# A two-layer graph network: layer 2 walks the nodes from the last block to the first, gathers without bounds checks

### Which function is being tuned?

```python
def reference(x, src, dst, edge_attr_16, ...):
    h = maximum(layernorm(x), 0)
    x = x + L0(h, (src, dst), edge_attr_16)      # GATv2 attention: gathers xl[src], xr[dst], softmax per dst,
                                                 # segment sum, batch norm, gelu
    h = maximum(layernorm(x), 0)
    x = x + L1(h, (src, dst))
    return x

def L1(x, edge_index):                            # graph convolution with self loops
    row, col = concat([src, arange(N)]), concat([dst, arange(N)])
    deg = segment_sum(ones, col); dis = rsqrt(deg)
    msgs = (x @ W)[row] * (dis[row] * dis[col])[:, None]
    return segment_sum(msgs, col) + b
```

### What does the change do?

Layer 2 takes the edges in the reversed order that layer 1 uses, and the banks from the last (rows `(BANKS - 1) * BANK` on) to the first; the step tables, the rows of seeds, x1 rows, stores and the scale columns are turned round to match. The partial bank (its last tiles lie past N) now comes first, and the tables run over 784 node tiles instead of 782; the number of batches stays 148. Independently of that, all gathers (L584, L593, L1272) carry no bounds check, and the scatter (L426) takes its bound from a register that is loaded once instead of from a constant.

```diff
+            last_row = pool.value_load(last_node[0:1, 0:1], min_val=0, max_val=N - 1)
             for j in range(BLOCKS):
...
                     pool.indirect_dma_start(
                         agg, bass.IndirectOffsetOnAxis(ap=row_i[:, a:a + 1].bitcast(U32), axis=0),
-                        rec[:, a, 0:ROW], None, bounds_check=N - 1, oob_is_err=False).then_inc(stored[j % 2], 16)
+                        rec[:, a, 0:ROW], None, bounds_check=last_row, oob_is_err=False).then_inc(stored[j % 2], 16)
...
                                     xg[s][:, a:a + D], None, x,
                                     bass.IndirectOffsetOnAxis(ap=idx_stage[s][:, i:i + 1].bitcast(U32), axis=0),
-                                    bounds_check=N - 1, oob_is_err=False).then_inc(gathered[s], 16)
+                                    bounds_check=None).then_inc(gathered[s], 16)
...
-                    dve.tensor_copy(last_tile, last_i)
+                    dve.tensor_scalar(last_tile, last_i, -1.0, float(LAST_BLOCK), ALU.mult, ALU.add)
...
-                    dve.tensor_scalar(step_base[:, :], at_j[:, 0:STEP_COLS], float(P), None, ALU.mult)
+                    dve.tensor_scalar(step_base[:, :], at_j[:, 0:STEP_COLS], -float(P), float(LAST_BLOCK * P), ALU.mult, ALU.add)
...
-                    dve.tensor_scalar(po, steps_i, TILES_BANK - 1, None, ALU.bitwise_and)
+                    dve.tensor_scalar(po, steps_i, TILES_BANK - 1, TILES_BANK - 1, ALU.bitwise_and, ALU.bitwise_xor)
...
+        def first_row(b):
+            return (BANKS - 1 - b) * BANK
...
                 def bank_rows(table, b):
-                    return table[b * BANK:(b + 1) * BANK, :].rearrange("(t p) c -> p t c", p=P)
+                    r = first_row(b)
+                    return table[r:r + BANK, :].rearrange("(t p) c -> p t c", p=P)
...
-                        sp.wait_ge(out_stored[b % XS_RING], 16 * (b // XS_RING))
+                        sp.wait_ge(out_stored[b % XS_RING], 16 * (b // XS_RING + (b % XS_RING == 0)))
...
                             msgs[:, i * D:(i + 1) * D], None, vt,
                             bass.IndirectOffsetOnAxis(ap=src_e[:, i:i + 1].bitcast(U32), axis=0),
-                            bounds_check=N - 1, oob_is_err=False).then_inc(msg_in[g % MSG_RING], 16)
+                            bounds_check=None).then_inc(msg_in[g % MSG_RING], 16)
...
-                        n = b * TILES_BANK + t
+                        n = (BANKS - 1 - b) * TILES_BANK + t
...
-    ends = np.concatenate([np.ascontiguousarray(inputs["dst"]), np.full(pad, N, np.int32)])
-    starts = np.concatenate([np.ascontiguousarray(inputs["src"]), np.zeros(pad, np.int32)])
-    arrays["src_cols"] = np.ascontiguousarray(starts.reshape(ET, P).T)
-    arrays["dst_rows"] = ends.reshape(ET, P)
+    arrays["src_cols"] = np.ascontiguousarray(arrays["src"].reshape(ET, P).T)
+    arrays["dst_rows"] = np.ascontiguousarray(arrays["dst"][1:1 + EP].reshape(ET, P))
```

More of the change, by code:

```diff
@@ L57 @@
 NTILES = -(-N // P)
+TILES_BANK = 8
+BANK = TILES_BANK * P
+BANKS = -(-N // BANK)
+NP = BANKS * BANK
+LAST_BLOCK = BANKS * TILES_BANK - 1
 BATCH = 8
 OH_RING = 4
-BATCHES = -(-(ET + NTILES) // (BATCH * OH_RING)) * OH_RING
+BATCHES = -(-(ET + BANKS * TILES_BANK) // (BATCH * OH_RING)) * OH_RING
 LAG = OH_RING - 1
@@ L65 @@
 assert BATCHES % OH_RING == 0 and TURNS % OH_RING == 0 and TURNS * BATCH <= STEPS
[L66 to L69, removed]
 ACC = 7
@@ L146, in build @@
         blocks_needed = sb("blocks_needed", [1, CHUNKS], I32)
+        last_node = sb("last_node", [1, 1], I32)
         att_b = sb("att_b", [P, D])
@@ L265, in _ @@
                 pool.memset(chunk_first[:, 0:1], N - CHUNK).then_inc(chunks_known, 1)
+                pool.iota(last_node[:, :], pattern=[[0, 1]], base=N - 1, channel_multiplier=0).then_inc(chunks_known, 1)
                 pool.iota(row_n, pattern=[[1, ET]], base=0, channel_multiplier=0).then_inc(chunks_known, 1)
@@ L274, in _ @@
                 pool.wait_ge(ident_zero, 2)
+                pool.wait_ge(chunks_known, 8)
             @block.vector
@@ L291, in _ @@
                 dve.wait_ge(edges_in, 96)
-                dve.wait_ge(chunks_known, 7)
+                dve.wait_ge(chunks_known, 8)
                 dve.tensor_tensor(same, dst_i[:, :], prev_i[:, :], ALU.is_equal)
@@ L595, in _ @@
                         bass.IndirectOffsetOnAxis(ap=step_i[:, c:c + 1].bitcast(U32), axis=0),
-                        bounds_check=ET - 1, oob_is_err=False).then_inc(step_rows_in, 16)
+                        bounds_check=None).then_inc(step_rows_in, 16)
                 pool.wait_ge(step_rows_in, 16 * STEP_COLS)
@@ L894, in step_tables @@
                     dve.drain()
-                    dve.tensor_scalar(step_base[:, :], at_j[:, 0:STEP_COLS], float(P), None, ALU.mult)
+                    dve.tensor_scalar(step_base[:, :], at_j[:, 0:STEP_COLS], -float(P), float(LAST_BLOCK * P), ALU.mult, ALU.add)
                     dve.tensor_scalar(at_j[:, ASK:ASK + 1], at_j[:, ASK:ASK + 1], -1.0, None, ALU.add)
                     dve.drain()
-                    dve.tensor_scalar(whole_j[:, 0:STEP_COLS], at_j[:, 0:STEP_COLS], float(NTILES - 1), None, ALU.min)
+                    dve.tensor_scalar(whole_j[:, 0:STEP_COLS], at_j[:, 0:STEP_COLS], float(LAST_BLOCK), None, ALU.min)
                     dve.tensor_copy(whole_j[:, STEP_COLS:ASK + 1], at_j[:, STEP_COLS:ASK + 1])
@@ L1242, in store @@
                     sp.wait_ge(added, sp.value_load(done_tab[0:1, b:b + 1], min_val=1, max_val=TURNS))
-                    whole = min(TILES_BANK, (N - b * BANK) // P)
-                    rest = min(N - b * BANK, BANK) - whole * P
-                    sp.dma_start(out[b * BANK:b * BANK + whole * P, :].rearrange("(t p) c -> p t c", p=P),
+                    r = first_row(b)
+                    whole = min(TILES_BANK, (N - r) // P)
+                    rest = min(N - r, BANK) - whole * P
+                    sp.dma_start(out[r:r + whole * P, :].rearrange("(t p) c -> p t c", p=P),
                                  t3(x1_of(b), D)[:, 0:whole, :]).then_inc(out_stored[b % XS_RING], 16)
                     if rest:
-                        sp.dma_start(out[b * BANK + whole * P:N, :],
+                        sp.dma_start(out[r + whole * P:N, :],
                                      x1_of(b)[0:rest, whole * D:(whole + 1) * D]).then_inc(out_stored[b % XS_RING], 16)
@@ L1259, in _ @@
                 for s in range(XS_RING):
-                    sp.wait_ge(out_stored[s], 16 * (len(range(s, BANKS, XS_RING)) + (s == (BANKS - 1) % XS_RING)))
+                    sp.wait_ge(out_stored[s], 16 * (len(range(s, BANKS, XS_RING)) + (s == 0)))
             @block.gpsimd
```

### What did one profiled run look like?

One profiled execution on the slowest core, in us unless ns is written; L12 is line 12 of the kernel. 1 busy time (PEld: TensorE's weight loads), 2 busy tenths in 40 slices (PEclk: granted clock), 3 DMA queues, 4 the chain that ended last, 5 costly groups with the idle time before them and its releaser, 6 DMA issues. The chain is left out here.

```text
span 2313.7 us, 34739 instructions
## 1 busy us (share of the span) xinstructions
PE 1406.6 (61%) x7037; PEld 1099.7 (48%) x7039; DVE 1581.8 (68%) x4551; ACT 1129.8 (49%) x2952; POOL 1654.5 (72%) x1592
## 2 busy tenths in 40 slices
PE   1331625344251625444488888888535789999998
PEld 1220514233140423233345555554335689999998
DVE  5547676674857667585699999998543566666766
ACT  1442626354351626343399999999201234444444
POOL 6777777777777777777777777777377777777500
PEclk9665867667585867666677777888655555555555
DMA  6431413233241423121367777775453467788875
GB/s 89 98 84 44 122 35 103 74 92 83 55 121 26 121 53 103 46 64 25 99 206 222 235 228 218 227 224 160 150 89 67 103 135 161 169 181 188 177 169 116
DMA packets 445814, 287.07 MB, mean 124 GB/s; under 512 B 363298, under 2 KB 394384, under 8 KB 445682
## 3 DMA queue, kind: packets, MB, share of 16 engines
q1 hardware_dynamic: 388455, 237.18, 37.5%
q0 software_dynamic: 50496, 48.42, 10.3%
q10 hardware_dynamic: 6730, 0.21, 0.7%
HBM read 172.85 MB, written 116.72 MB: 125 GB/s over the span
## 5 line engine op out<-in xcount | busy, mean ns | idle before, releaser
L584 POOL DMA_INDIRECT work<-in_x,idx_stage x784 | 809.9, 1033 | 250.0 <-issue 238.6
L1345 PE MATMUL ps<-rec,work 128*128 x2368 | 525.1, 423 | 101.0 <-POOLq L1268 64.8
L1345 PEld LDWEIGHTS ps<-rec,work 128*128 128x128 f32 x2368 | 511.5, 331 | 115.3 <-issue 114.3
L426 POOL DMA_INDIRECT agg<-rec,row_i x392 | 441.7, 1127 | 119.4 <-issue 118.8
L1272 POOL DMA_INDIRECT rec<-vt,edge_tab x392 | 390.9, 997 | 120.1 <-issue 113.2
L737 PE MATMUL ps<-ident,work 128*128 128x128 f32 x392 | 85.0, 383 | 464.7 <-ACT work L625 464.6
L625 ACT ACTIVATE work<-work,small 128x64 f32<-128x64 f32 x784 | 265.8, 426 | 125.5 <-DVE small L850 125.5
L737 PEld LDWEIGHTS ps<-ident,work 128*128 128x128 f32 x392 | 65.2, 196 | 476.3 <-ACT work L625 476.3
L1295 ACT ACTIVATE ps<-ps,rec 128x64 f32<-128x64 f32 x784 | 168.2, 303 | 240.4 <-PE ps L1345 238.4
L1376 DVE TENSOR_TENSOR work<-ps,norm_x 128x1024 f32<-128x1024 f32 x152 | 185.8, 1222 | 126.8 <-PE ps L1345 117.4
L675 ACT ACTIVATE work<-work,nw 128x64 f32<-128x64 f32 x735 | 248.3, 427 | 0.6 <-DVEq L1052 0.6
(11 more groups left out here) (218 smaller groups left out, 2189.2 us busy)
## 6 DMA issues: line engine op xcount, KB each, us to landing
work<-in_x SPq DMA_DIRECT2D x98, 512.0 KB, 4.3
agg<-work SPq DMA_DIRECT2D x49, 520.0 KB, 4.5
work<-agg SPq DMA_DIRECT2D x49, 520.0 KB, 4.2
x1t<-work SPq DMA_DIRECT2D x49, 512.0 KB, 5.1
vt<-work SPq DMA_DIRECT2D x49, 512.0 KB
work<-vt SPq DMA_DIRECT2D x98, 256.0 KB
work<-x1t SPq DMA_DIRECT2D x98, 256.0 KB
out_x<-work SPq DMA_DIRECT2D x97, 256.0 KB, 2.9
```

The lines of the kernel that those rows point to most:

```text
L426: pool.indirect_dma_start(agg, bass.IndirectOffsetOnAxis(ap=row_i[:, a:a + 1].bitcast(U32), axis=0), rec[:, a, 0:ROW], None, bounds_check= ...
L584: pool.indirect_dma_start(xg[s][:, a:a + D], None, x, bass.IndirectOffsetOnAxis(ap=idx_stage[s][:, i:i + 1].bitcast(U32), axis=0), bounds_ ...
L1345: last = pe.matmul(acc[:, bass.ds(to[k], D)], onehot[:, r * OH + k * P:r * OH + (k + 1) * P], msgs[:, bass.ds(of[k], D)], start=False, sto ...
```

### How long did it take before?

| | before |
|---|---|
| time, median of 3 | 2319.85 us (2315.97 to 2320.12) |
| the profiled execution's own time | 2315.57 us |
| its span | 2313.7 us |
| TensorE matmul busy | 1406.6 us, 61% |
| VectorE busy | 1581.8 us, 68% |
| ScalarE busy | 1129.8 us, 49% |
| GpSimd busy | 1654.5 us, 72% |
| mean granted clock of TensorE | 0.661 of full speed |

### What was predicted before the run?

The prediction took TensorE's own pace, 3.65 us a batch, to bound reversed layer 2. Order, layer 1's missing check and scatters gave 2320 - 82 - 30 - 8 = 2200 us, with 2140 to 2246 as the range.

### Faster or slower?

Run time went down by 5.0%.

| | before | after |
|---|---|---|
| time, median | 2319.98 us (2315.97 to 2323.45, 4 runs) | 2203.94 us (2199.49 to 2207.47, 4 runs) |
| ratio after / before | | 0.9499 (95% interval 0.9476 to 0.9523) |
| span of the profiled execution | 2313.7 us | 2200.9 us |

The change makes the kernel 116 us faster, 5.0%. First the page's slices of after, which are 55.0 us long; layer 2 is the last 10 and a bit.

A forecast was written before the change was run, and what follows sets the result against it.

The forecast's parts named there:

- TensorE starves at the start of layer 2 and bounds it when the order is reversed: Layer 2: forward matmuls start at the gathers' pace, one batch per 10 us; reversed, gathers end some 50 us before TensorE.
- 82 us of it: Layer 2 reversed: 148 batches at 3.65 us, 540 us from 1686, plus tail; span 2232 us instead of 2313.7.
- The way to end slower: seed loads, stores and gathers hold each batch of the sparse part to over 4.3 us: Layer 2's sparse part: DMA traffic makes layer 2 take over 636 us, time about 2330 us; slower given 0.02.
- The check costs 0.05 us a gather, discounted to 30 us: Layer 1's 784 gathers: a bound's register write in each 0.30 us gap, estimated 0.05 us, 39 us in all, discounted to 30.
- The scatters shrink too, for 8 us: Scatters, with the bound loaded once, get shorter; this can give back up to 10 us, counted as 8 in the sum.
- The 14 us: Last node chunk: about 14 us of waiting for the scatters, read from a profile row.
- Layer 2's gathers are off the path afterwards: Layer 2 reversed: its gathers, 392 x 1.30 us, about 510 us, stay ahead of TensorE and no longer set the time.
- The bounds of the range: Whole kernel: 2238 us without any gain from the check, 2148 with 0.1 us per gather; range 2140 to 2246 us.

### Why was the prediction right, and where three of its terms were off?

The forecast was 2200 us, with 2140 to 2246 as the range; measured were 2203.94 us. **The main cause is the order of layer 2**: in forward order TensorE waited for the message gathers of the dense first banks, and with the blocks reversed no such wait is left in its trace. That is 76.2 us of the 112.8 us by which the span shrank. The second cause is the missing bounds check of layer 1's 784 gathers, 41.2 us. With the reversal alone the kernel took 2238.12 us against 2317.58; with only the gathers' checks taken out, in forward order, 2269.23.

*TensorE starves at the start of layer 2 and bounds it when the order is reversed.* Right. The stretch from its first matmul to the end went from 627.6 to 551.4 us. The trace names the wait. L1268 is where GpSimd reports a group of 8 message tiles as landed; these are TensorE's matmuls and weight loads of layer 2 before (waited for: us, times, longest us):

```profile
PEld ps L1345 <- issue: 114.3, 69, 7.0
...
PE ps L1345 <- POOLq L1268: 64.8, 16, 6.8
```

After the change the matmuls have no wait for the messages, and 39.6 us stand where 114.3 did (weight loads overlap the matmuls, so the two waits do not add up):

```profile
PEld ps L1355 <- issue: 39.6, 56, 6.2
```

That it was the wait for messages, and nothing else about dense banks, is shown by the forward kernel with seven of eight message gathers left out: its layer 2 took 553.0 us, and its wait for them fell from 64.8 to 6.7 us. With the checks kept and the order reversed, the last gather started 51 us ahead of the last matmul, where about 50 had been forecast.

*82 us of it.* Off by 6: 76.2 us in the trace of the changed kernel. The mis-sized term is the pace, forecast at 3.65 us a batch. From the first to the last start of a matmul there are 544.4 us, which is 3.68 us a batch and 4 us more in all; the tail of 7.0 us behind the last start, where 6 had been taken, is 1 us more. The traffic of the gathers does not explain it: in forward order without seven eighths of them the pace was 3.69 us ((2237.9 - 1691.9) / 148). Of each batch 3.52 us are matmuls (521.4 / 148); the rest are gaps between them.

*The way to end slower: seed loads, stores and gathers hold each batch of the sparse part to over 4.3 us.* It did not come. From 1750 to 1850 us after the change, in sparse banks and with the DMA engines 0.85 to 0.88 busy, TensorE did 213 and 221 matmuls in 50 us each, 3.62 to 3.76 us a batch of 16.

*The check costs 0.05 us a gather, discounted to 30 us.* The size was right, its place was not. The prediction put it in the 0.30 us gap, as a register write ahead of each gather. The write is there (29 ns each, 784 of them for layer 1 before, none after), but not in the gap: the last of them started at 1045.3 us, 16 us ahead of the last gather at 1061.4. The gap stayed 0.30 us without them, and the gather's own busy time fell from a median of 997 to 944 ns; what in the gather takes these 53 ns is not shown. The 784 gathers were busy for 809.9 us before and 768.7 after, 41.2 us less, and the scatters began 41.2 us earlier. The estimate of 39 us was thus near for a reason that does not hold, and the discount from 39 to 30 us was the wrong step of this term. With only these 784 gathers unchecked, in reversed order, the kernel took 2198.9 us: in this order the gain of the check lies in layer 1. The Trainium skill's page "DMA: Bandwidth & Descriptors", section "SWDGE vs HWDGE vs iDMA", says that DMAs issued from GpSimd have their descriptors computed by a program on GpSimd's own cores. What the traces show agrees with that: the check was paid as busy time of each gather on GpSimd, 997 ns against 944.

*The scatters shrink too, for 8 us.* Wrong. One scatter took 983 ns before and 982 after: it keeps its check and only loses the register write, which ran ahead as well (the last at 1605.3 us, the last scatter at 1622.5). The stretch from the first to the last scatter grew by 4.8 us. Of these, 4.4 are time in which GpSimd waited for earlier scatters to land (5.0 us against 0.6). A kernel with the very same code up to layer 2 as the one before had 565.9 us in this stretch against 559.8, so the growth is a difference between executions and not the change. What was right is that the end of the node stage hangs on the scatters: between the last scatter and the first matmul of layer 2 there are 63.6 and 63.4 us. The 14 us that the prediction took for the wait were read from a row in which TensorE waits for VectorE (13.9 us); VectorE's own wait lies behind it. These are the waits of VectorE in the last chunks of the node stage, before and then after (engine, line, waited for: us, times, longest us):

```profile
DVE work L1124 <- DMA vt<-work: 16.5, 1, 16.5
```

```profile
DVE work L1129 <- DMA vt<-work: 21.7, 1, 21.7
```

VectorE stands still for 16.5 and 21.7 us until a store of `vt` has gone out. SyncE issues in order, and the timeline of its queue after the change (start us, us, issue) shows what held that store:

```profile
1588.29 0.33 SPq L542 DMA_DIRECT2D work<-agg  x1
1588.67 0.43 SPq L546 DMA_DIRECT2D x1t<-work  x1
1589.14 0.43 SPq L552 DMA_DIRECT2D vt<-work  x1
```

The load of the last chunk's aggregates (L542), which waits for the last block of scatters, stands ahead of it and was issued 1.3 us after the last scatter had ended on GpSimd (1587.0 us); the stores follow at once. SyncE's queue had stood still at that load for 24.8 us, until GpSimd reported the block of scatters as landed (L425).

*Layer 2's gathers are off the path afterwards.* Right. With them checked or unchecked in reversed order, layer 2 took 552.9 or 551.4 us. In forward order the same 52 ns gave 9 us.

*The bounds of the range.* With 0.1 us a gather the prediction's own terms give 2320 - 82 - 78 - 8 = 2152 us, not 2148; its 2238 without any gain from the check leaves out the 8 us of the scatters too. The forecast does not hang on either.

The errors partly cancelled: 6 us too much for the order, 11 too little for the check (41 against 30), 8 too much for the scatters, and 5 more lost there in this execution. In the span that is 112.8 us where 120 had been forecast. The forecast came as near as it did in part by luck: the order was sized from rows of the trace, but the check's price was an estimate without a row, and the scatters' gain rested on a misread one.

### What carries over to other kernels?

When one engine produces at a steady rate what another consumes unevenly, look at the two rates over the stage and not at their totals: here gathers of 510 us and matmuls of 544 us fitted beneath each other in one direction and cost 76 us in the other. Walk the work so that the slow producer gets ahead while its consumer is busy with work of another kind. And of a back-to-back row of DMAs on GpSimd, each instruction is on the path where the row sets the pace, so that 50 ns in one are worth 40 us; the same 50 ns are worth nothing where the row runs ahead of its user.

### What did the runs show of the hardware?

An indirect gather of 128 rows took GpSimd 997 ns with a bounds check and 944 without, in layer 1 as in layer 2, and 0.30 us stood between two of them in both cases. The register write of 29 ns that belongs to each checked one cost nothing that shows: the last one of layer 1 started 16 us ahead of its gather. A scatter of 128 rows took 982 ns, with its bound as a constant or in a register.

TensorE's granted clock stayed at 0.50, the lower of its two levels (1.2 of 2.4 GHz), in all of layer 2, with the matmuls busy for 521 of 544 us. These are windows of the kernel after, over all its engines (PE, PEld, DVE, ACT, POOL busy with counts, clock, DMA share, GB/s); the first two hold 16 matmuls of line L818 each:

```profile
1596.40:1600.20 3.80, 3.76 (x16) 3.47 (x16) 3.60 (x4) 2.63 (x3) 2.94 (x3) 0.50 0.64 237
...
1611.90:1614.00 2.10, 2.02 (x16) 1.86 (x16) 2.10 (x2) 2.08 (x2) 0.00 (x0) 1.00 0.00 0
...
1649.50:2193.90 544.40, 520.98 (x2368) 510.34 (x2368) 380.34 (x448) 224.06 (x873) 357.89 (x380) 0.50 0.73 163
```

The same 16 matmuls take 3.76 us at 0.50 and 2.02 us at 1.00. If layer 2's went alike (an estimate from these two), its 521 us of matmuls would be 280, and the gathers' 490 us would bound it instead. What kept the clock low is open; no run tried it. The Trainium skill's page "TensorE: Matmul & The Clock Gate", section "Part 1: The HAM clock gate (the "warmup" mystery)", says that the throttled state is the default and that activity releases it. In layer 2 the trace does not agree: 96% busy, and 0.50 throughout.
